# Gated cross attention and FFN on one core: the row means of rows 2 to 7 take another way to their place along the free axis, and the statistics of a row are computed at another point of VectorE's order

## The chip, the cores and the metric

The kernel runs on one core of one Trainium2 chip. The metric is the device time of one execution in microseconds, from first to last instruction with what lies around them. The kernel before took 591.9 us (median of three executions, 591.7 to 592.33).

## The reference, cut to what matters

```python
# x, ctx: (8, 256, 1024) f32; gate_w, up_w: (2752, 1024); down_w: (1024, 2752), values on the fp8 grid
def _layernorm(x, eps=1e-05):
    m = jnp.mean(x, axis=-1, keepdims=True); v = jnp.var(x, axis=-1, keepdims=True)
    return (x - m) / jnp.sqrt(v + eps)

def _L0_xattn_ref(key, value, query):              # key = value = ctx, query = layernorm(x)
    sim = jnp.einsum('ncs,nds->ncd', key, query) * KC ** (-0.5)
    sim = softmax(sim, axis=1)                     # over the keys
    return jnp.einsum('ncd,nds->ncs', sim, value)

def _L0_ffn_ref(x, ...):                           # each linear rounds its input to fp8 e4m3 first
    hidden = silu(fq_linear(x, gate_w)) * fq_linear(x, up_w)
    return fq_linear(hidden, down_w)

x = x + tanh(g_xattn) * _L0_xattn_ref(ctx, ctx, _layernorm(x))
x = x + tanh(g_ffn) * _L0_ffn_ref(_layernorm(x), ...)
```

The dimension names of the printed code are those of the original. In the kernel x is handled as 8 batch rows of 256 x 1024. For each batch row it forms the scores from x minus its mean, transposed, and the transposed context; a softmax whose scale carries the reciprocal standard deviation; and the product with the context.

## The kernel before

A "row" below is one of the 8 batch rows: 256 positions, held as two tiles of 128 partitions (t = 0, 1) by 1024 values. All FFN weights stay in SBUF once loaded. The work is a software pipeline over rows. While TensorE does the FFN of row b, the attention of row a = b + 1 is threaded between its steps, and the quantised input of row a's FFN is made at the end of row b.

**TensorE** (`row`, L641) goes through eleven pairs p of 128-wide blocks of the inner dimension. For each it runs a gate product and an up product (`product`, L558; 16 matmuls of 128x256 at L573 for a full pair). Before the up product of p = 3 it transposes the two blocks of means of row a (`transpose_means`, L474, matmuls at L480). Before the up product of p = 4 it computes the scores (`scores`, L503, matmuls at L485), and around p = 5 and 6 it applies the probabilities (L517). Then come the 88 matmuls of the down projection (L586), whose four results g = 0 to 3 are complete after half, three quarters and all of that phase (0 and 1 together).

**VectorE** (`row`, L940) has its order written out by hand. For each p it does `hidden_product` (L817), `hidden_exponent` (L832), `hidden_range` (L838), `hidden_add` (L843), `hidden_subtract` (L853) and `hidden_clip` (L858). TensorE's gate product of pair p waits for `hidden_product` of pair p - 2 (L567). With row a threaded in: `ln1_stats(a, t)` at p = 0 and 1 (L710, L714, L719, and at L732 the mean of every position spread along 128 columns of the tile `means`), `norm1` and `centre(a, 0)` at p = 2, `centre(a, 1)` at p = 3 (L768, the transposed x in the tile `xT` minus the transposed means in PSUM), then the softmax parts at p = 4, the residual and the statistics of the second norm at p = 6. At the end of the row it quantises the four pieces j of row a's FFN input (`row_add` L869, `row_subtract` L878, `row_clip` L884); the last of these frees `xT`, since the tile z lies in it. Then the four `residual2` (L891) add the down projection to x.

**SyncE** (`row`, L265) issues nearly all transfers on one queue, in program order: the loads of x for row b + 2, once row b - 1 has been stored; the transposed context and the context, once scores and attention of row b + 1 are done; the four transposes of the quantised input (`turn_q`); the load of transposed x for row b + 2 into `xT` (L217); the stores of row b (L229), each after its `residual2`. At the opening, x of row 2 is loaded once the last piece of the down weights has landed (L253), and right behind it xT, the transposed context and the context of row 2. **GpSimd** issues the weight loads and takes the power -1/2 of each variance (L309). **ScalarE** has silu (L393), the exponentials and the scaled copies of x (L369, L374).

The first two rows (`opening(a)`) are handled apart: their means are transposed on TensorE in both kernels. Rows 2 to 6 of TensorE and the powers of GpSimd are hardware loops; everything else is unrolled.

Of the kernel before, what the change touches and what calls it, by code (L numbers as in the profile page):

```python
# [40 lines left out]
def gated_xattn_ffn(nc, x, x_t, ctx, ctx_t, scalars, gate_main, gate_tail, up_main, up_tail,  # L41
# [5 lines left out]
    with es:  # L47
# [3 lines left out]
        def ps(name):  # L51
            return es.enter_context(nc.psum_tensor(name, [P, 512], f32))
# [52 lines left out]
        den = sb("den", [P, TT], f32)  # L105
        rden = sb("rden", [P, TT], f32)

        ps_gate = [ps("ps_gate0"), ps("ps_gate1")]
        ps_up = [ps("ps_up0"), ps("ps_up1")]
        ps_down = [ps("ps_down0"), ps("ps_down1")]  # L110
# [25 lines left out]
        s_rstd = sem("rstd_ready")  # L136
        s_copied = sem("means_copied")
        s_mean = sem("means_transposed")
        s_turned = sem("row0_context_transposed")
        s_ctxt_row0 = [sem(f"row0_ctxT_written{h}") for h in range(2)]  # L140
        s_xturned = sem("row0_x_transposed")
# [32 lines left out]
        def opening(a):  # L174
            return isinstance(a, int) and a < 2
# [35 lines left out]
        @block.sync  # L211
        def _(sp):
            def load_x(a, t, landed):
                sp.dma_start(xs[a % NX][:, t, :], x[a, t * P:(t + 1) * P, :]).then_inc(landed, 16)

            def load_xt(a, to, landed):
                sp.dma_start(to[:, :, :], x_t[a, :, :, :]).then_inc(landed, 16)  # L217

            def load_ctxt(a, to, landed):
                for h in range(2):  # L220
                    ks = slice(4 * h, 4 * h + 4)
                    sp.dma_start(to[:, ks, :], ctx_t[a, :, ks, :]).then_inc(landed[h], 16)

            def load_ctx(a, to, landed):
                sp.dma_start(to[:, :, :], ctx[a, :, :].rearrange("(t p) n -> p t n", p=P)).then_inc(landed, 16)

            def store(b, t):
                sp.wait_ge(s_out, NG * b + HALVES * (t + 1))
                sp.dma_start(out[b, t * P:(t + 1) * P, :], xs[b % NX][:, t, :]).then_inc(s_store[t], 16)  # L229

            def store_half(b, g):
                t, h = divmod(g, HALVES)
                sp.wait_ge(s_out, NG * b + g + 1)
                sp.dma_start(out[b, t * P:(t + 1) * P, h * 512:(h + 1) * 512],
                             xs[b % NX][:, t, h * 512:(h + 1) * 512]).then_inc(s_store[t], 16)

            def turn_q(a, j):
                w, t = divmod(j, TT)
                sp.wait_ge((s_gate, s_up)[w], PAIRS * a)
                sp.wait_ge(s_q, NJ * a + j + 1)  # L240
                sp.dma_start_transpose(qT[:, w, :, t * P:(t + 1) * P], qrow[:, j % 2, :]).then_inc(s_qt[j], 16)

            load_x(0, 0, s_x_first[0][0])
            for t in range(TT):
                sp.dma_start(ctx_sb[:, t, :], ctx[0, t * P:(t + 1) * P, :]).then_inc(s_ctx_row0[t], 16)
            load_x(0, 1, s_x_first[0][1])
            for t in range(TT):
                load_x(1, t, s_x_first[1][t])
            load_xt(1, xT_row1, s_xt_row1)
            load_ctxt(1, ctxT_row1, s_ctxt_row1)  # L250
            load_ctx(1, ctx_row1, s_ctx_row1)

            sp.wait_ge(s_wd[last_piece], 32)  # L253
            for t in range(TT):
                load_x(2, t, s_x[t])
            sp.wait_ge(s_q, 2 * NJ)
            load_xt(2, xT, s_xt)
            sp.wait_ge(s_score, 2 * TT)
            load_ctxt(2, ctxT, s_ctxt)
            sp.wait_ge(s_att, 2 * NG)  # L260
            load_ctx(2, ctx_sb, s_ctx)
            for t in range(TT):
                store(0, t)

            def row(b):  # L265
                for t in range(TT):
                    sp.wait_ge(s_store[t], 16 * b)
                    sp.wait_ge(s_x[t], 16 * b)
                    load_x(b + 2, t, s_x[t])
                sp.wait_ge(s_score, TT * (b + 2))  # L270
                load_ctxt(b + 2, ctxT, s_ctxt)
                sp.wait_ge(s_att, NG * (b + 2))
                load_ctx(b + 2, ctx_sb, s_ctx)
                for j in range(NJ):
                    turn_q(b + 1, j)
                load_xt(b + 2, xT, s_xt)
                for t in range(TT):
                    store(b, t)

            for b in range(1, BATCH - 2):  # L280
                row(b)
            for j in range(NJ):
                turn_q(BATCH - 1, j)
            for t in range(TT):
                store(BATCH - 2, t)
            for g in range(NG):
                store_half(BATCH - 1, g)
            for t in range(TT):
                sp.wait_ge(s_store[t], 16 * (BATCH - 1 + HALVES))
# [154 lines left out]
        def _(pe):  # L444
# [29 lines left out]
            def transpose_means(a):  # L474

                pe.wait_ge(s_copied, TT * a + TT)
                if not opening(a):
                    pe.wait_ge(s_out, NG * (a - 1))
                for t in range(TT):
                    m = pe.transpose(mean_bank(a)[:, t * P:(t + 1) * P], means[:, t, :], ident[:, :])  # L480
                m.then_inc(s_mean, 1)
# [20 lines left out]

            def scores(a):  # L503
                landed = s_ctxt_row1 if group(a) else s_ctxt
                for t in range(TT):
                    for k in range(KD):
                        if t == 0 and k % 4 == 0:
                            pe.wait_ge(s_centred, NG * a + k // 4 + 1)
                            pe.wait_ge(landed[k // 4], 16 if group(a) else 16 * a - 16)
                        if t == 1 and k == 0:  # L510
                            pe.wait_ge(s_centred, NG * a + NG)
                        score_step(a, t, k)
# [128 lines left out]
            def row(b, following):  # L641
                a = b + 1
                for p in range(PAIRS):
                    product(b, p, 0)
                    if following:
                        if p == 3:
                            transpose_means(a)
                        if p == 4:
                            scores(a)
                        if p == 6:  # L650
                            attend(a, 2)
                            attend(a, 3)
                    product(b, p, 1)
                    if following:
                        if p == 5:
                            attend(a, 0)
                            attend(a, 1)

                down(b, (0, 1))
                if following:  # L660
                    pe.wait_ge(s_x1, NG * a + NG)
                down(b, (2,))
                down(b, (3,))
# [7 lines left out]
        def _(dve):  # L671
# [56 lines left out]
            def ln1_moments(a, t):  # L728
                need(row_at["sums", t])
                need(aggregate(a, t))  # L730
                variance(a, t)
                dve.tensor_scalar(means[:, t, :], ident[:, :], 0.0, mv[group(a)][:, t:t + 1, 0], ALU.mult, ALU.add)\  # L732
                    .then_inc(s_copied, 1)

            def ln1_stats(a, t, i):
                ln1_sums(a, t, i)
# [5 lines left out]
                return mark(dve.tensor_scalar(srstd[group(a)][:, :], rstd[group(a)][:, :], SCORE_SCALE, None, ALU.mult))  # L742

            def mean_of(a, t):
                return mean_bank(a)[:, t * P:(t + 1) * P].rearrange("p (o n) -> p o n", o=1).to_broadcast([P, 4, P])

            def centre_row0(t):
                dve.wait_ge(s_mean_row0, t + 1)
# [8 lines left out]
            def centre(a, t):  # L757
                at = xT_row1 if group(a) else xT

                if t == 0:  # L760
                    dve.wait_ge(s_mean, a)
                    if group(a):
                        dve.wait_ge(s_xt_row1, 16)
                    else:
                        dve.wait_ge(s_xt, 16 * a - 16)
                for h in range(2):
                    v = at[:, 4 * h:4 * h + 4, t * P:(t + 1) * P]
                    dve.tensor_tensor(v, v, mean_of(a, t), ALU.subtract).then_inc(s_centred, 1)  # L768
# [171 lines left out]
            def row(b, i, following):  # L940
# [8 lines left out]
                for p in range(PAIRS):  # L949
# [23 lines left out]
                        if p in (5, 6):  # L973
                            norm2(1, p - 5)
                    if attends:
                        if p in (0, 1):
                            ln1_stats(a, p, n)
                        if p in (2, 3):
                            centre(a, p - 2)
                        if p == 6:  # L980
                            for t in range(TT):
                                norm2(a, t)
                        if p == 4:
                            for t in range(TT):
                                normalise(a, t)
# [14 lines left out]
                if following:  # L1000
# [8 lines left out]
                    row_clip(2)  # L1009
                    row_subtract(a, 3)  # L1010
                    row_clip(3)
                for g in range(NG):
                    residual2(b, g, i)

# [42 lines left out]
```

## Time and profile before

| | |
|---|---|
| median of three executions | 591.9 us |
| profiled execution, its time | 591.6 us |
| profiled execution, its span | 589.5 us |
| granted TensorE clock | 1.0 of full speed |
| TensorE matmuls (PE) | 579.7 us busy, 98% |
| VectorE (DVE) | 479.6 us busy, 81% |
| ScalarE (ACT) | 174.1 us busy, 30% |
| GpSimd (POOL) | 43.5 us busy, 7% |
| DMA | 63.43 MB, mean 108 GB/s |

All times of a view are microseconds from the start of the span of the one profiled execution. Busy shares are averages over the whole span; they don't tell which engine sets the end of a stage. For that the chain of waits is read: it starts at the last instruction and goes back at each step to what released it. In the views PE is TensorE's matmuls, PEld its weight loads, DVE VectorE, ACT ScalarE, POOL GpSimd, and SPq SyncE's queue. Matmuls are pipelined, so a matmul's duration is longer than the time by which it moves the next one.

### The profile page before, as it was taken

Reading aid. Unit: us, or ns where it says so; the run is one execution under the profiler, and the core shown is the slowest. Engines: PE = TensorE matmul, PEld = TensorE weight load, DVE = VectorE, ACT = ScalarE, POOL = GpSimd, SP = SyncE. Lnnn points to the kernel's source line nnn. Section 1 sums busy time; section 2 is a strip of 40 time slices with the busy share of each in tenths; the row PEclk is TensorE's granted clock in tenths of the full one; section 3 lists DMA queues with packets and bytes.
Section 4 is the critical chain, followed back from the end, with each engine's and each line's share of the span. In section 5 each row is a group of like instructions: output and inputs, shape, how many; then the busy total and the mean of one; then the engine's idle time right before and its main releaser. Section 6 shows DMA issues by size and latency. Waiting matters only on the chain.

```text
span 589.5 us, 10058 instructions
## 1 busy us (share of the span) xinstructions
PE 579.7 (98%) x4031; PEld 421.3 (71%) x4048; DVE 479.6 (81%) x1047; ACT 174.1 (30%) x219; POOL 43.5 (7%) x73
## 2 busy tenths in 40 slices
PE   7999999999999999999999999999999999999997
PEld 7658865886748776587756868478674886748863
DVE  4998996878988689796897879977899778986861
ACT  2084145131431324223431224312153131431210
POOL 3452100100001000010000100000000100000000
PEclk9999999999999999999999999999999999999999
DMA  8999998832045220532117221180212500040001
GB/s 308 272 212 213 211 213 185 334 134 73 1 93 192 73 72 19 131 136 71 71 23 190 72 72 71 36 236 27 86 42 54 160 0 0 1 107 37 1 1 71
DMA packets 41677, 63.43 MB, mean 108 GB/s; under 512 B 29040, under 2 KB 29040, under 8 KB 40496
## 3 DMA queue, kind: packets, MB, share of 16 engines
q1 hardware_dynamic: 35456, 46.14, 25.4%
q0 software_dynamic: 6048, 16.91, 14.6%
q8 instruction: 16, 0.26, 0.2%
q14 instruction: 13, 0.11, 0.0%
q10 hardware_dynamic: 144, 0.00, 0.0%
HBM read 65.28 MB, written 8.39 MB: 125 GB/s over the span
## 4 chain that ended last, share of the span: by engine, by line
PE 88%; DMA 8%; DVE 3%; issue 1%; POOL 0%
PE ps_up L573 22%; PE ps_gate L573 22%; PE ps_down L586 12%; PE ps_misc L586 12%; PE ps_misc L485 9%; PE ps_misc L517 7%; DMA w_down<-down_main 7%; PE ps_gate L578 1%; DMA x_row<-x 1%; DVE w_down L869 1%; PE ps_gate L517 1%; PE ps_up L517 1%; DVE xT L753 0%; DVE qrow L878 0%; DVE stats L710 0%
## 5 line engine op out<-in xcount | busy, mean ns | idle before, releaser
L573 PE MATMUL ps_gate<-qT,w_gate 128*128 128x256 bf16 x1344 | 161.3, 273 | 0.3 <-issue 0.3
L573 PE MATMUL ps_up<-qT,w_up 128*128 128x256 bf16 x1344 | 161.1, 273 | 0.2 <-ACT qT L384 0.2
L573 PEld LDWEIGHTS ps_gate<-qT,w_gate 128*128 128x128 bf16 x1344 | 131.2, 98 | 21.2 <-issue 4.5
L573 PEld LDWEIGHTS ps_up<-qT,w_up 128*128 128x128 bf16 x1344 | 130.6, 98 | 21.2 <-issue 5.0
L393 ACT ACTIVATE act_sb<-ps_gate,fac 128x512 f32<-128x512 f32 x80 | 54.7, 686 | 253.6 <-DVE hq L858 150.8
L817 DVE SCALAR_TENSOR_TENSOR act_sb<-ps_up,fac,act_sb 128x512 f32<-128x512 f32 x80 | 59.8, 748 | 40.0 <-PE ps_up L573 35.0
L586 PE MATMUL ps_misc<-w_down,hq 128*128 128x512 bf16 x344 | 80.1, 379 | 0.4
L586 PE MATMUL ps_down<-w_down,hq 128*128 128x512 bf16 x343 | 78.8, 379 | 1.2 <-DMA w_down<-down_main 0.7
L586 PEld LDWEIGHTS ps_misc<-w_down,hq 128*128 128x128 bf16 x352 | 34.4, 98 | 41.6
L586 PEld LDWEIGHTS ps_down<-w_down,hq 128*128 128x128 bf16 x352 | 34.2, 98 | 40.1 <-issue 1.2
L843 DVE SCALAR_TENSOR_TENSOR act_sb<-hmag,act_sb 128x512 f32<-128x512 bf16 x88 | 60.3, 685 | 0.9
L853 DVE SCALAR_TENSOR_TENSOR hq<-hmag,act_sb 128x512 bf16<-128x512 bf16 x88 | 59.9, 680 | 0.0
L309 POOL TENSOR_TENSOR rstd<-veps,nhalf 128x1 f32<-128x1 f32 x32 | 24.4, 763 | 442.6 <-DVE veps L719 442.6
L485 PE MATMUL ps_misc<-ctxT,xT 128*128 128x256 f32 x224 | 50.0, 380 | 0.7 <-ACT ctxT L354 0.3
L369 ACT ACTIVATE zmag<-x_row,nm2r,rs2r 128x1024 bf16<-128x1024 f32 x28 | 34.6, 1238 | 51.8 <-DVE qrow L884 51.4
L710 DVE BATCH_NORM_STATS2 stats<-x_row 128x6 f32<-128x512 f32 x64 | 41.0, 682 | 7.0 <-DMA x_row<-x 6.5
L485 PEld LDWEIGHTS ps_misc<-ctxT,xT 128*128 128x128 f32 x224 | 41.6, 190 | 6.9 <-DVE xT L753 1.3
L517 PE MATMUL ps_misc<-ctx_sb,qrow 128*128 128x512 f32 x96 | 43.2, 593 | 0.0
L832 DVE TENSOR_SCALAR hmag<-act_sb 128x512 uint16<-128x512 uint16 x88 | 36.9, 419 | 0.3
L878 DVE SCALAR_TENSOR_TENSOR qrow<-zmag,xT 128x1024 bf16<-128x1024 bf16 x28 | 34.1, 1219 | 0.5 <-PE ps_up L554 0.2
L374 ACT ACTIVATE xT<-x_row,nm,rs 128x1024 f32<-128x1024 f32 x28 | 34.4, 1228 | 0.0
L869 DVE SCALAR_TENSOR_TENSOR xT<-zmag,xT 128x1024 f32<-128x1024 bf16 x28 | 34.1, 1217 | 0.2 <-issue 0.2
(103 smaller groups left out, 401.2 us busy)
## 6 DMA issues: line engine op xcount, KB each, us to landing
x_row<-x SPq DMA_DIRECT2D x16, 512.0 KB, 4.2
out<-x_row SPq DMA_DIRECT2D x14, 512.0 KB, 6.9
xT<-x_t SPq DMA_DIRECT2D x6, 1024.0 KB, 6.8
ctxT<-ctx_t SPq DMA_DIRECT2D x12, 512.0 KB, 4.7
ctx_sb<-ctx SPq DMA_DIRECT2D x6, 1024.0 KB, 4.9
w_gate<-gate_main POOLq DMA_DIRECT2D x10, 512.0 KB, 18.6
w_up<-up_main POOLq DMA_DIRECT2D x10, 512.0 KB, 20.5
w_down<-down_main POOLq DMA_DIRECT2D x2, 1536.0 KB, 37.8
```

Of the source, the lines that this page charges most:

```text
L369: act.activation(zmag_slot(a, j), xs[i][:, t, :], ACT.Identity, bias=nm2r[:, t, w:w + 1], scale=rs2r[:, t, w:w + 1]).then_inc(s_zmag, 1)
L393: act.activation(act_sb[:, p % 2, :], ps_gate[p % 2][:, :], ACT.Silu, scale=fac[:, 2:3]).then_inc(s_silu, 1)
L485: m = pe.matmul(ps_misc[t][:, 0:SEQ], left[:, k, t * P:(t + 1) * P], right[:, k, :], start=(k == 0), stop=(k == KD - 1))
L517: m = pe.matmul(attend_bank(a, g)[:, :], probs_of(a)[:, t, c * P:(c + 1) * P], right[:, t, h * 512:(h + 1) * 512], start=(t == 0), stop=(t ...
L573: m = pe.matmul(bank[p % 2][:, i * SEQ:(i + 1) * SEQ], wt[:, p, k, i * P:(i + 1) * P], qT[:, w, k, :], start=(k == 0), stop=(k == KD - 1))
L586: m = pe.matmul(down_bank(b, g)[:, :], hq[:, k, t * P:(t + 1) * P], w_down[:, k, h * 512:(h + 1) * 512], start=(k == 0), stop=(k == KI - 1))
L710: n = mark(dve.bn_stats(stats[group(a)][:, t, h, :], xs[i][:, t, h * 512:(h + 1) * 512]))
L817: dve.scalar_tensor_tensor(out=v, in0=ps_up[p % 2][:, :], scalar=fac[:, 3:4], in1=v, op0=ALU.mult, op1=ALU.mult).then_inc(s_h, 1)
L832: at["exponent"] = mark(dve.tensor_scalar(hmag[:, p % 2, :].bitcast(u16), high, 0x7F80, 0x0040, ALU.bitwise_and, ALU.bitwise_or))
L843: at["sum"] = mark(dve.scalar_tensor_tensor(out=v, in0=hmag[:, p % 2, :], scalar=ROUND, in1=v, op0=ALU.mult, op1=ALU.add))
L853: at["rounded"] = mark(dve.scalar_tensor_tensor(out=hq_pair(p), in0=hmag[:, p % 2, :], scalar=-ROUND, in1=act_sb[:, p % 2, :], op0=ALU.mul ...
L869: row_at["sum", j] = mark(dve.scalar_tensor_tensor(out=v, in0=zmag_slot(a, j), scalar=1.5 * MIN_NORMAL * ROUND, in1=v, op0=ALU.max, op1=AL ...
```

## The change

- **Means.** For a = 2 to 7 TensorE no longer transposes the means and VectorE no longer spreads them. SyncE stores the 256 means of the row from the tile `mv0` to a new DRAM tensor `mean_rows` (4-byte elements), waits for that store, and loads the 256 values as one line into all 128 partitions of `means`. `centre` reads its means from SBUF instead of PSUM and waits for that load.
- **Statistics.** `ln1_stats` of row b + 2 runs on VectorE at the end of row b, between the last `row_clip` and the first `residual2`; before, it ran at p = 0 and 1 of row b + 1.
- **Waits.** TensorE's wait for `residual2` of row a - 2 moves from `transpose_means` (p = 3) to the head of `scores` (p = 4).
- **SyncE's order.** `turn_means(b + 2)` stands between the load of transposed x and the stores of row b. For a = 2 it stands behind the context load and ahead of the stores of row 0.

```diff
+            def turn_means(a):
+                sp.wait_ge(s_var, 2 * TT * a + TT)
+                sp.dma_start(mean_rows[a, :].rearrange("(t p) -> p t", p=P), mv[0][:, :, 0],
+                             allow_slow_non_contiguous=True).then_inc(s_mean_out, 16)
+                sp.wait_ge(s_mean_out, 16 * (a - 1))
+                sp.dma_start(means[:, :, :].rearrange("p t n -> p (t n)"),
+                             mean_rows[a:a + 1, :].to_broadcast([P, SEQ])).then_inc(s_mean_in, 16)
...
             load_ctx(2, ctx_sb, s_ctx)
+            turn_means(2)
             for t in range(TT):
                 store(0, t)
...
                 load_xt(b + 2, xT, s_xt)
+                turn_means(b + 2)
                 for t in range(TT):
                     store(b, t)
...
             def scores(a):
                 landed = s_ctxt_row1 if group(a) else s_ctxt
+                if not opening(a):
+                    pe.wait_ge(s_out, NG * (a - 1))
...
                     if following:
-                        if p == 3:
-                            transpose_means(a)
                         if p == 4:
                             scores(a)
...
-                dve.tensor_scalar(means[:, t, :], ident[:, :], 0.0, mv[group(a)][:, t:t + 1, 0], ALU.mult, ALU.add)\
-                    .then_inc(s_copied, 1)
+                if opening(a):
+                    dve.tensor_scalar(means[:, t, :], ident[:, :], 0.0, mv[group(a)][:, t:t + 1, 0], ALU.mult, ALU.add)\
+                        .then_inc(s_copied, 1)
...
                 if t == 0:
-                    dve.wait_ge(s_mean, a)
                     if group(a):
+                        dve.wait_ge(s_mean, 1)
                         dve.wait_ge(s_xt_row1, 16)
                     else:
+                        dve.wait_ge(s_mean_in, 16 * a - 16)
                         dve.wait_ge(s_xt, 16 * a - 16)
...
                     if attends:
-                        if p in (0, 1):
-                            ln1_stats(a, p, n)
...
                     row_clip(3)
+                if b + 2 < BATCH:
+                    for t in range(TT):
+                        ln1_stats(b + 2, t, (i + 2) % NX)
                 for g in range(NG):
                     residual2(b, g, i)
```

## Rows read from the trace of the kernel before

**Rows 1.** Page, part 1 (busy us, share, instructions) and part 4 (chain by engine)
```profile
PE 579.7 (98%) x4031; PEld 421.3 (71%) x4048; DVE 479.6 (81%) x1047; ACT 174.1 (30%) x219; POOL 43.5 (7%) x73
...
PE 88%; DMA 8%; DVE 3%; issue 1%; POOL 0%
```

**Rows 2.** Chain of waits in order of time, row 2: start us, us, what
```profile
182.51 1.75 PE ps_gate L573 x16
...
186.01 1.75 PE ps_gate L573 x16
187.97 1.75 PE ps_up L573 x16
...
191.47 6.91 PE ps_misc L485 x32
```

**Rows 3.** Chain of waits, the stretch 75 to 125 us (row 1)
```profile
111.74 1.75 PE ps_gate L573 x16
...
116.98 0.22 PE ps_misc L480 x2
...
120.69 4.32 PE ps_misc L485 x20
```

**Rows 4.** Groups of instructions by form: busy us, mean ns | idle before
```profile
L480 PE MATMUL ps_misc<-ident,means 128*128 128x128 f32 x12 | 2.3, 273 | 0.0
```

**Rows 5.** Timeline of VectorE, rows 1 to 2: start us, us, engine, instruction [idle before]
```profile
171.77 0.43 DVE L884 TENSOR_SCALAR qrow<-qrow 128x1024 bf16<-128x1024 bf16 x1
172.23 1.41 DVE L891 SCALAR_TENSOR_TENSOR x_row<-ps_down,fac,x_row 128x512 f32<-128x512 f32 x2
...
179.13 0.75 DVE L817 SCALAR_TENSOR_TENSOR act_sb<-ps_up,fac,act_sb 128x512 f32<-128x512 f32 x1 [2.81 <-PE ps_up L573]
...
180.58 1.28 DVE L710 BATCH_NORM_STATS2 stats<-x_row 128x6 f32<-128x512 f32 x2
...
182.21 0.28 DVE L732 TENSOR_SCALAR means<-ident,mv 128x128 f32<-128x128 f32 x1
...
189.50 1.27 DVE L768 TENSOR_TENSOR xT<-xT,ps_misc 128x512 f32<-128x512 f32 x2
```

**Rows 6.** Timeline of SyncE's queue, end of row 1
```profile
173.56 0.57 SPq L217 DMA_DIRECT2D xT<-x_t  x1
```

**Rows 7.** DMA issues from 173.5 to 174.1 us: KB each, us to landing
```profile
xT<-x_t SPq DMA_DIRECT2D x1, 1024.0 KB, 6.7
```

**Rows 8.** Timeline of VectorE, rows 0 to 1
```profile
98.68 0.43 DVE L884 TENSOR_SCALAR qrow<-qrow 128x1024 bf16<-128x1024 bf16 x1
...
104.15 1.41 DVE L891 SCALAR_TENSOR_TENSOR x_row<-ps_down,fac,x_row 128x512 f32<-128x512 f32 x2 [5.04 <-PE ps_down L586]
...
108.36 0.75 DVE L817 SCALAR_TENSOR_TENSOR act_sb<-ps_up,fac,act_sb 128x512 f32<-128x512 f32 x1 [1.49 <-PE ps_up L573]
...
118.73 1.28 DVE L768 TENSOR_TENSOR xT<-xT,ps_misc 128x512 f32<-128x512 f32 x2
```

**Rows 9.** Timeline of SyncE's queue, end of row 0
```profile
100.59 0.81 SPq L214 DMA_DIRECT2D x_row<-x  x2
...
102.97 0.47 SPq L225 DMA_DIRECT2D ctx_sb<-ctx  x1
```

**Rows 10.** DMA issues by short windows between 100.5 and 106.3 us
```profile
x_row<-x SPq DMA_DIRECT2D x1, 512.0 KB, 3.2
...
x_row<-x SPq DMA_DIRECT2D x1, 512.0 KB, 4.1
...
ctx_sb<-ctx SPq DMA_DIRECT2D x1, 1024.0 KB, 11.9
...
out<-x_row SPq DMA_DIRECT2D x1, 512.0 KB, 10.5
```

**Rows 11.** Page, part 6: DMA issues, KB each, median us to landing
```profile
out<-x_row SPq DMA_DIRECT2D x4, 256.0 KB, 2.0
...
sc<-scalars ACTq DMA_DIRECT2D x1, 4.0 KB, 5.1
```

More of the change, by code:

```diff
@@ L106, in gated_xattn_ffn @@
         rden = sb("rden", [P, TT], f32)
+        mean_rows = nc.dram_tensor("mean_rows", (BATCH, SEQ), f32, kind="Internal").ap()
         ps_gate = [ps("ps_gate0"), ps("ps_gate1")]
@@ L138, in gated_xattn_ffn @@
         s_mean = sem("means_transposed")
+        s_mean_out = sem("means_in_dram")
+        s_mean_in = sem("means_loaded")
         s_turned = sem("row0_context_transposed")
@@ L476, in transpose_means @@
                 pe.wait_ge(s_copied, TT * a + TT)
-                if not opening(a):
-                    pe.wait_ge(s_out, NG * (a - 1))
                 for t in range(TT):
@@ L744, in mean_of @@
             def mean_of(a, t):
-                return mean_bank(a)[:, t * P:(t + 1) * P].rearrange("p (o n) -> p o n", o=1).to_broadcast([P, 4, P])
+                mean = mean_bank(a)[:, t * P:(t + 1) * P] if group(a) else means[:, t, :]
+                return mean.rearrange("p (o n) -> p o n", o=1).to_broadcast([P, 4, P])
             def centre_row0(t):
```

## The prediction

> **What bounds the kernel now.** I read the page first, then the chain of waits, then the timelines of the two places that the change touches. The page shows TensorE busy for 98% of the span and 88% of the chain on it [rows 1]; VectorE's 81% is large, but what counts is whether TensorE ever waits for it. The chain in order of time answers that: through rows 1 to 7 it is an unbroken run of matmul pieces. A product of 16 matmuls takes 1.75 us, the next begins where it ends, and one row follows the other without a wait for VectorE, ScalarE or a DMA. So in the steady rows only what leaves TensorE's own stream shortens the kernel, and VectorE's work counts only if it becomes late enough to stop TensorE.
>
> **TensorE, the term that pays.** The change takes two f32 transposes out of the stream in each of six rows (b = 1 to 6). In row 1 the chain gives the pair 0.22 us [rows 3]. In row 2 the gate product of p = 3 starts at 186.01 and the up product behind the transposes at 187.97, 1.96 us for a step that takes 1.75 us elsewhere: 0.21 us [rows 2]. The other four rows repeat this. I take 0.215 us, and 6 x 0.215 = 1.3 us. From above the removal could be worth the whole busy time of the group, 2.3 us for the twelve [rows 4], if the stream lost all of it; the chain's pitch says no, as the ends of these matmuls overlap with the next product. From below it is worth nothing if a new wait eats it, which is the rest of this text. The wait for `residual2` moves to the scores; what it waits for was done a third of a row earlier, so it stays free.
>
> **VectorE, steady rows.** Before, a tile's statistics take from 180.58 to 182.21 = 1.63 us and the spread of its mean about 0.2 us more [rows 5]. The change drops the spread (12 times, 2.3 us in all, hidden) and moves 2 x 1.63 = 3.3 us to the end of the row. There the last `row_clip` ends at 172.20 and the four `residual2` begin at 172.23 [rows 5]. With 3.3 us between them they begin at 175.5, when all four down results are ready or just so (the last is released about 175.5). Two of them take 1.4 us, four about 2.7 us, so they end at 178.2. The next `hidden_product` can't start before TensorE's up product at 179.13, since VectorE sits idle for 2.81 us before it [rows 5]. The whole move fits, with 0.9 us over, and even without that cover the gate product of p = 2 at 182.51 [rows 2] needs that `hidden_product` only by then, which leaves 2.6 us more. Cost: 0. In return p = 0 and 1 lose about 3.7 us of VectorE work, and `centre(a, 0)` comes about 1.3 us earlier than 189.50. TensorE wasn't waiting for it, so this gains nothing by itself.
>
> **The way of the means, steady rows.** SyncE has issued the load of transposed x at 173.56 [rows 6] and then waits for the variances, ready at 175.5. Ahead on the queue is 1 MB that lands at 173.56 + 6.7 = 180.3 [rows 7], and I take it that the small store lands behind it. Only then is the broadcast load issued. No row shows a store of 4-byte pieces or a broadcast of 1 KB lines. The nearest rows are the stores of 256 KB in an empty queue, 2.0 us, and the broadcast of the scalars at cold start, 5.1 us [rows 11]; 0 is no possible lower end for a trip to DRAM, and the worst end is that of a store behind other traffic, 10.5 us [rows 10]. I take 1 us beyond the queue for the store and 2.5 us for the load, as the 256 KB store is the nearest: loaded at about 184. The subtraction wants it at 188.2. The real deadline is the scores at 191.47 - 0.2 = 191.3 [rows 2], less 0.65 us for the first half of the subtraction: 190.6. That is over 6 us of slack. At 5.1 us for both it is 180.3 + 10.2 = 190.5, still just in time. At 10.5 us each from the issue it is 196.5 and costs 5.9 us in each row, 35 us in all.
>
> The stores of row b now stand behind the wait for the store of the means, so they go out at about 181 to 182 instead of 174. Behind them are the loads of x for row b + 2, which move from 181.6 to some 189; these are now needed at the end of that row, 50 us later, and the transposed context that follows isn't issued before 198. Cost: 0. The transposes of the quantised input stand ahead of `turn_means` and don't move.
>
> **The opening, where it is tight.** Row 2's statistics move to the end of row 0, and there its x isn't loaded yet. Before, VectorE ends `row_clip` at 99.11 and then idles 5.04 us until the down results at 104.15 [rows 8]. The two tiles of x are issued at 100.59 and, half of the pair's 0.81 us later, 101.0 [rows 9] and take 3.2 and 4.1 us [rows 10]: landed at 103.8 and 105.1. So VectorE waits for a DMA: statistics of tile 0 from 103.85 to 105.5, of tile 1 to 107.1, `residual2` to 109.9, against about 106.9 before. `hidden_product` of p = 0 starts at 109.9 instead of 108.36 [rows 8] and ends at 110.7. TensorE wants it for the gate product of p = 2 at 111.74 [rows 3]. It is hidden with 1.0 us to spare; p = 0 and 1 then have 3.7 us less on VectorE, and at p = 2 it is back on time.
>
> The store of the means of row 2 is issued at 107.1, behind 4 MB of loads of which the last, the context issued at 102.97 [rows 9], lands 11.9 us later [rows 10], at 114.9. With 1 and 2.5 us as above the means are in at about 118.4. VectorE would come to the subtraction at 117.4 instead of 118.73 [rows 8]. The scores want its first half at 120.69 - 0.2 = 120.5 [rows 3], so the deadline is 119.8. That leaves 1.4 us, the smallest slack on this way. At 5.1 us for the load alone it is 115.9 + 5.1 = 121.0, and TensorE stops for 1.2 us, once. With the store of row 0 no longer sharing the queue the context may land a little sooner, which I leave out.
>
> What the order on the queue does is told by the landings: x at 103.8 and 105.1, the context at 114.9, and the store issued at about 105.6 at 116.1 [rows 9, 10], each in its order of issue, though a store of this kind takes 2.0 us in an empty queue [rows 11]. The Trainium skill's page "DMA: Bandwidth & Descriptors", section "Queues, rings and completion order", says that a transfer's semaphore write lands only after every earlier write of that DMA engine. By that the signal of the tiny store can't overtake the 4 MB, and the trace's landings agree. The same page, "Anatomy of one DMA", gives about 2.0 us of fixed cost to a transfer and says that waiting for a receipt from DRAM is most of it. Counted twice behind 114.9 that would be 118.9, still inside the deadline, and the sum would stay at -1.3 us.
>
> **Sum.** -1.3 us (TensorE) + 0 (VectorE) + 0 (means, steady) + 0 (opening) = -1.3 us. The profiled execution goes from a span of 589.5 to 588.2 and from 591.6 to 590.3 us; the median of the runs lies 0.3 us above that execution, so 591.9 - 1.3 = 590.6 us. A measurement of this kernel tells about 0.2%, 1.2 us, from no change, so the forecast lies just beyond that line.
>
> **Rivals.**
> 1. The means of row 2 come late, in the opening only. For it: 1.4 us of slack against a price known only between 2.0 and 5.1 us, behind 4 MB. Against it: the nearest row is the short one. It costs between 0 and about 1.4 us: 590.9 to 592.0 us, taken as 591.6. Chance 17%.
> 2. The way over DRAM is slow in every row: 4-byte pieces, a wait and a second trip. It decides from 10.3 us behind the xT load (190.6 - 180.3) for both trips; from there each us costs 6 us, and with the worst end it is 591.9 + 35 - 1.3 = 625 us; at 1 us past the deadline 596.6 us. It is the one that ends slower. For it: no row shows such a transfer. Against it: the slack is twice what the nearest rows ask for. Chance 8%.
> 3. The two transposes are worth less than the pitch says (the matmul stream keeps part of the gap at the place of p = 3, or the new waits at the scores put a gap there): gain 0.5 to 1.1 us, 591.1 us. Chance 12%.
> 4. VectorE gains more than I say: it is unloaded at p = 0 to 3, where it runs densest. Against it: TensorE never waits for it before. It would have to show as a row shorter than 70.5 us: 590.0 or less. Chance 5%.
>
> **How the numbers follow.** The forecast has 58%. It lies so near to the 1.2 us line that it gives faster in four of five of its cases. Faster: 0.58 x 0.8 + 0.05, and a little from the mild end of rival 1: 0.52. Slower: rival 2 and an unforeseen remainder: 0.10. Within 0.2%: 0.38. The range goes from 590.0 (the transposes worth some more than their pitch) to 592.2 (rival 1 at its worst and the spread of the runs).
>
> **What would show it.** Right: no L480 on `ps_misc`, the up product of p = 3 starting 1.75 us after its gate product, rows repeating after 70.56 us instead of 191.47 - 120.69 = 70.78 [rows 2, 3], `residual2` starting about 3.3 us after the last `row_clip` and `hidden_product` of p = 0 still released by TensorE. In the opening: VectorE waiting for x around 99.1 to 103.8, and the subtraction near 118. Wrong: TensorE idle before the scores with VectorE's subtraction as its releaser (rivals 1 and 2, told apart by whether it is in row 1 alone), idle before the gate product of p = 2, or a gap left at p = 3.

## The result: 603.8 us, 2% slower, and the profile after

The changed kernel took 603.8 us (median of four executions, 601.5 to 605.4) against 591.8 for the kernel before on the same chip: ratio 1.020, 95% interval 1.017 to 1.023. Forecast were 590.6 us and a range to 592.2. It went the way of rival 2: the trip of the means over DRAM is slow in every row. More than half of the loss, though, fell in row 1, the place of rival 1.

The page of the changed kernel, parts 1, 2 and 4, answers [rows 1]. The profiled execution took 602.6 us with a span of 600.5.

```profile
PE 583.5 (97%) x4019; PEld 422.5 (70%) x4036; DVE 479.8 (80%) x1035; ACT 174.3 (29%) x219; POOL 37.8 (6%) x73
...
PEclk9999999989999999999999999999999999999999
...
PE 60%; DVE 21%; DMA 13%; issue 4%; ACT 1%; DVEq 0%
PE ps_up L587 18%; PE ps_gate L587 16%; DMA mean_rows<-mv 9%; PE ps_misc L497 7%; PE ps_misc L531 7%; PE ps_misc L600 5%; PE ps_down L600 5%; DMA means<-mean_rows 4%; DVE qrow L893 4%; DVE xT L884 3%; DVE stats L722 2%; DVE hq L868 2%; DVE xT L783 2%; DVE act_sb L832 1%; DVE qrow L899 1%
```

TensorE still looks busy for 97% of the span, yet its share of the chain fell from 88% to 60%. What took the place is, in each of rows 2 to 6, a chain of quantisation on VectorE, the store of the means (9% in all) and their load (4%). This is why the busy share isn't the thing to read: one wait of a microsecond a row moves it by a point and the chain by a quarter.

The chain in order of time, rows 1 and 2, answers [rows 2, 3]:

```profile
119.00 1.75 PE ps_gate L587 x16
120.75 4.43 issue
125.17 8.83 PE ps_misc L497 x32
...
176.93 1.23 DVE qrow L893
181.89 11.18 DMA mean_rows<-mv
193.09 4.05 DMA means<-mean_rows
201.06 1.22 DVE xT L783 x2
202.32 3.72 PE ps_misc L497 x16
```

In row 1 TensorE is idle for 4.43 us ahead of the scores, and the scores then take 8.83 us. The chain puts this wait down to "issue", but VectorE's timeline below shows what it is: the first half of the subtraction ends at about 125.1, and the scores start at 125.17. In row 2 the store takes 11.18 us from issue to landing and the load 4.05.

VectorE's timeline, answering [rows 5, 8]; the bracket is the idle time before and its releaser:

```profile
104.19 1.29 DVE L722 BATCH_NORM_STATS2 stats<-x_row 128x6 f32<-128x512 f32 x2 [4.33 <-DMA x_row<-x]
...
107.57 1.41 DVE L906 SCALAR_TENSOR_TENSOR x_row<-ps_down,fac,x_row 128x512 f32<-128x512 f32 x2
...
110.21 0.74 DVE L832 SCALAR_TENSOR_TENSOR act_sb<-ps_up,fac,act_sb 128x512 f32<-128x512 f32 x1
...
124.38 1.29 DVE L783 TENSOR_TENSOR xT<-xT,means 128x512 f32<-128x512 f32 x2 [6.60 <-DMA means<-mean_rows]
...
178.52 1.28 DVE L722 BATCH_NORM_STATS2 stats<-x_row 128x6 f32<-128x512 f32 x2
...
181.89 1.41 DVE L906 SCALAR_TENSOR_TENSOR x_row<-ps_down,fac,x_row 128x512 f32<-128x512 f32 x2
...
185.53 0.75 DVE L832 SCALAR_TENSOR_TENSOR act_sb<-ps_up,fac,act_sb 128x512 f32<-128x512 f32 x1 [0.91 <-PE ps_up L587]
...
197.16 1.29 DVE L783 TENSOR_TENSOR xT<-xT,means 128x512 f32<-128x512 f32 x2 [2.48 <-DMA means<-mean_rows]
...
200.98 1.29 DVE L783 TENSOR_TENSOR xT<-xT,means 128x512 f32<-128x512 f32 x2
```

The moved statistics behave as forecast: 3.37 us in row 1, `residual2` right behind, and VectorE still idles 0.91 us for TensorE before `hidden_product` of p = 0. The means are what comes late: 6.60 us of waiting in row 1 and 2.48 in row 2.

TensorE's timeline in rows 2 and 4, with the gate product of p = 4 and the scores of either tile:

```profile
195.74 1.91 PE L587 MATMUL ps_gate<-qT,w_gate 128*128 128x256 bf16 x16
197.99 3.71 PE L497 MATMUL ps_misc<-ctxT,xT 128*128 128x256 f32 x16 [0.34 <-DVE xT L783]
202.32 3.72 PE L497 MATMUL ps_misc<-ctxT,xT 128*128 128x256 f32 x16 [0.61 <-DVE xT L783]
...
341.96 3.62 PE L497 MATMUL ps_misc<-ctxT,xT 128*128 128x256 f32 x16
345.83 3.72 PE L497 MATMUL ps_misc<-ctxT,xT 128*128 128x256 f32 x16 [0.26 <-DVE xT L783]
```

Where the time went, by the starts of the gate product of p = 4 in rows 1 to 6 (118.83, 195.74, 267.77, 340.21, 411.29 and 483.11 in TensorE's timeline): the steps are 76.91, 72.03, 72.44, 71.08 and 71.82 us where a row without any stall takes 70.56, as in the kernel without the trip below (`e2_no_turning`). The excess is 6.35 us for row 1 and 1.47, 1.88, 0.52 and 1.26 us for rows 2 to 5, 11.5 us together. Row 1 is thus over half of the loss of this execution, 600.5 - 588.2 = 12.3 us of span against that kernel.

The 6.35 us are 4.43 of idle time, 1.76 by which the scores are longer (8.83 us from first start to last end, where `e6_packed_early` below shows 7.07 without a gap), and 0.16 of overlap with the product before, which a gap takes away. Windows over the changed kernel: us, busy us (and instructions) of each engine, granted clock, DMA share and GB/s.

```profile
124.00:126.00 2.00, 0.83 (x4) 0.72 (x5) 1.62 (x3) 0.00 (x0) 0.00 (x0) 0.95 0.97 395
126.00:128.00 2.00, 2.00 (x6) 1.65 (x5) 2.00 (x6) 0.00 (x0) 0.00 (x0) 0.50 0.72 205
128.00:130.00 2.00, 2.00 (x8) 1.63 (x8) 2.00 (x5) 1.81 (x2) 0.00 (x0) 0.70 0.85 258
130.00:132.00 2.00, 2.00 (x11) 1.77 (x10) 0.67 (x3) 0.81 (x3) 0.00 (x0) 1.00 0.28 107
```

Behind the idle time the granted clock falls to 0.50, the lower of its two levels (1.2 against 2.4 GHz): TensorE is busy throughout but has 6 score matmuls in those 2 us where it has 11 at full clock. The gaps of 0.3 to 0.7 us in rows 2 to 6 bring no such fall: the windows around them show 1.00.

### The profile page after: what moved, and what is told of

Same layout as the page of the kernel before. It is cut to its first block, busy times and chain, and to the rows that moved or that the text cites. A ratio compares the mean times of both kernels' runs of the same rounds, so it can differ in the third digit from the quotient of the medians.

```text
span 600.5 us, 10028 instructions
## 1 busy us (share of the span) xinstructions
PE 583.5 (97%) x4019; PEld 422.5 (70%) x4036; DVE 479.8 (80%) x1035; ACT 174.3 (29%) x219; POOL 37.8 (6%) x73
## 4 chain that ended last, share of the span: by engine, by line
PE 60%; DVE 21%; DMA 13%; issue 4%; ACT 1%; DVEq 0%
PE ps_up L587 18%; PE ps_gate L587 16%; DMA mean_rows<-mv 9%; PE ps_misc L497 7%; PE ps_misc L531 7%; PE ps_misc L600 5%; PE ps_down L600 5%; DMA means<-mean_rows 4%; DVE qrow L893 4%; DVE xT L884 3%; DVE stats L722 2%; DVE hq L868 2%; DVE xT L783 2%; DVE act_sb L832 1%; DVE qrow L899 1%
## 5 line engine op out<-in xcount | busy, mean ns | idle before, releaser
L497 PE MATMUL ps_misc<-ctxT,xT 128*128 128x256 f32 x224 | 53.6, 394 | 8.0 <-issue 4.4
L722 DVE BATCH_NORM_STATS2 stats<-x_row 128x6 f32<-128x512 f32 x64 | 41.0, 683 | 11.9 <-DMA x_row<-x 11.4
L323 POOL TENSOR_TENSOR rstd<-veps,nhalf 128x1 f32<-128x1 f32 x32 | 18.7, 584 | 459.3 <-DVE veps L731 459.3
```

The lines of the kernel that those rows point to most:

```text
L497: m = pe.matmul(ps_misc[t][:, 0:SEQ], left[:, k, t * P:(t + 1) * P], right[:, k, :], start=(k == 0), stop=(k == KD - 1))
L722: n = mark(dve.bn_stats(stats[group(a)][:, t, h, :], xs[i][:, t, h * 512:(h + 1) * 512]))
```

## The experiments

Two theories stand at the start. **Q**: the store is slow because of what is ahead of it on the queue, 1 MB in a steady row; in row 1 4 MB were issued ahead, of which x, 1 MB, had landed before the statistics could start. **P**: the store is slow by itself, with two kinds: each piece costs (P1), or pieces that are neighbours in DRAM hold each other up (P2). Beside these stands the question whether the way of the means is all of it.

**The statistics alone** (`e1_stats_only`): the kernel before, with this edit.

```diff
-                        if p in (0, 1):
-                            ln1_stats(a, p, n)
...
                     row_clip(3)
+                if b + 2 < BATCH:
+                    for t in range(TT):
+                        ln1_stats(b + 2, t, (i + 2) % NX)
                 for g in range(NG):
```

> The kernel before with one part of the change: the statistics of row b + 2 stand at the end of row b, the means still go over TensorE. Theory A (all of the loss comes from the way of the means over DRAM): VectorE has room at the row's end, so 591.8 us within 0.2%, with the wait for x of row 2 (some 4.3 us of VectorE at 99 us) hidden. Theory B (the moved statistics make VectorE late, and the late DRAM load is only what the trace shows last): 593 us or more, with TensorE idle before the gate product of p = 2 or before the scores.

Measured: 591.7 us, ratio 1.0001 (0.9991 to 1.0010). VectorE waits 5.08 us for x of row 2 and begins `hidden_product` of row 1 at 110.68, and TensorE doesn't wait for it. Theory B falls: the move is free, though it gains nothing either.

**No turning** (`e2_no_turning`): the changed kernel without the two transfers and the wait for them.

```diff
-            turn_means(2)
...
-                turn_means(b + 2)
...
-                        dve.wait_ge(s_mean_in, 16 * a - 16)
```

> The changed kernel without any turning of the means of rows 2 to 7: no store, no load, and centre subtracts what the opening left in the tile. It leaves the right means out and shows what the change would give if the trip were free. Theory A: the prediction's term is right, 591.8 - 1.3 = 590.5 us, and the loss of 12 us is the trip alone. Theory B (something else in the change costs): above 592 us.

Measured: 590.3 us, ratio 0.9978 (0.9969 to 0.9988), span 588.2. The removed transposes are worth the 1.3 us of the sum. The chain of this kernel at the place of [rows 3]:

```profile
115.31 1.75 PE ps_gate L585 x16
117.05 1.75 PE ps_up L585 x16
118.80 1.75 PE ps_gate L585 x16
120.55 6.91 PE ps_misc L495 x32
```

The up product of p = 3 now starts 1.74 us after its gate product. So the whole loss, 603.8 - 590.3 = 13.5 us, is the trip with the wait for it. (It is a difference of medians, and the changed kernel alone spreads over 3.9 us.)

**The store first** (`e3_store_first`): for rows 3 to 7 the store is issued ahead of the load of transposed x. `turn_means` is split in two for this: `store_means` (its wait and the store) and `spread_means` (the wait for the store and the load).

```diff
+                store_means(b + 2)
                 load_xt(b + 2, xT, s_xt)
-                turn_means(b + 2)
+                spread_means(b + 2)
```

> The changed kernel with the store of the means ahead of the load of transposed x in rows 3 to 7 (the opening as in the change); the broadcast load stays behind it. Theory Q (the store is slow because it stands behind 1 MB on the same queue): it lands 2 to 3 us after its issue, the load is in some 9 us after the statistics, no stall in rows 2 to 6, about 596.5 us with the 6.3 us of row 1 left. Theory P (256 pieces of 4 bytes are slow by themselves, about 5 to 7 us whatever is ahead): it lands 6 to 8 us after its issue, still 3 to 4 us sooner than behind the load, so the stalls of rows 2 to 6 go as well; the two are told apart by the landing time, 2 to 3 against 6 to 8 us, and not by the total.

Measured: 601.1 us, ratio 1.016 (1.014 to 1.018). Both theories had expected the stalls of rows 2 to 6 to go and the time to fall to about 596.5; both missed, and the landing lies outside the 6 to 8 us of theory P as well. SyncE's queue, rows 1 to 2:

```profile
180.52 0.38 SPq L249 DMA_DIRECT2D mean_rows<-mv  x1
180.95 0.46 SPq L221 DMA_DIRECT2D xT<-x_t  x1
189.47 0.34 SPq L254 DMA_DIRECT2D means<-mean_rows  x1
```

The DMA issues of that stretch, KB and us to landing, of the transposed x issued at 180.95 and of the means:

```profile
xT<-x_t SPq DMA_DIRECT2D x1, 1024.0 KB, 13.6
...
means<-mean_rows SPq DMA_DIRECT2D x1, 128.0 KB, 6.9
```

The store has no load ahead of it, only the last transpose of the quantised input (issued at 178.5, landed 3.1 us later, so some 1 us of it is left), and still takes 189.47 - 180.52 = 8.95 us. Theory Q falls. And what it doesn't wait for itself it does to others: the load of transposed x behind it lands after 13.6 us instead of 5.4, and the broadcast load, behind that, after 6.9. The 2.2 us by which the store finished earlier were given back at the next place of the queue.

So the new order itself bought little. By the same steps as above, rows 2 to 5 exceed 70.56 us by 4.6 us together, where the changed kernel has 5.1. Row 1, whose code is the same in both, exceeds it by 5.19 instead of 6.35, mostly because its store happened to land 1 us sooner after its issue (11.4 us against 12.4). TensorE's timeline in row 1:

```profile
123.80 8.83 PE L501 MATMUL ps_misc<-ctxT,xT 128*128 128x256 f32 x32 [3.26 <-issue]
```

After 3.26 us of idle time the scores are as long as after 4.43: the lower clock cost 1.76 us again.

**Probes** (`e4_probes`, `e8_probes`): the kernel before, with unused transfers of a constant tile, issued by SyncE in an empty queue and waited for one by one, two of a form in each row (`take_probe` first waits for the context to land).

```diff
                 load_ctx(b + 2, ctx_sb, s_ctx)
+                take_probe(b)
                 for j in range(NJ):
```

> The kernel before, with transfers that nothing uses, issued by SyncE one at a time (each waited for before the next) in a stretch where its queue is empty, two alike in each row. Row 1: 256 pieces of 4 bytes, the form of the change. Row 2: 128 pieces of 4 bytes. Row 3: 128 pieces of 16 bytes. Row 4: a broadcast load of one line of 256 bytes to 128 partitions. Row 5: 256 pieces of 4 bytes, each 512 bytes from the next in DRAM. Theory Q: all stores land within 2 to 3 us, like the 2.0 us of a 256 KB store, and the load within 2 to 3 us. Theory P1 (each small piece costs time on its engine): 6 to 8 us for 256 pieces, half of that beyond a fixed 2 us for 128 of either size, and spacing changes nothing. Theory P2 (neighbouring small writes to one stretch of DRAM hold each other up): the spaced store of row 5 lands in 2 to 3 us, the dense one of row 1 in 6 to 8 us.

> The kernel before, with unused stores issued one at a time in an empty queue, two alike in each row. Row 1: 128 pieces of 8 bytes, dense in DRAM. Row 2: 256 pieces of 4 bytes, dense, each pair of a partition side by side. Row 3: 128 pieces of 4 bytes, 16 bytes apart. Row 4: 128 pieces of 4 bytes, 64 bytes apart. Row 5: 128 pieces of 4 bytes, 8 bytes apart. If what counts is how many pieces share a small stretch of DRAM, the landing falls from 8 us in row 2 over rows 5 and 3 to 2 us in row 4. If what counts is the size of a piece beside its neighbour, rows 1 and 4 are at 2 us and rows 2, 3 and 5 at 8 us.

Landings of the two of each form, from the DMA issues in a window around each:

| pieces | size | start to start in DRAM | us to landing |
|---|---|---|---|
| 256 (the change's form) | 4 bytes | 4 bytes | 8.3, 9.6 |
| 256 (a partition's two side by side) | 4 | 4 | 7.2, 7.5 |
| 128 | 4 | 4 | 8.1, 8.6 |
| 128 | 4 | 8 | 3.2, 3.6 |
| 128 | 8 | 8 | 2.8, 3.5 |
| 128 | 4 | 16 | 1.4, 2.1 |
| 128 | 16 | 16 | 1.4, 1.8 |
| 128 | 4 | 64 | 1.4, 1.4 |
| 256 | 4 | 512 | 1.9, 1.8 |
| 128 (load, one line of x to all partitions) | 256 | | 2.9, 2.8 |

The page of the first of the two kernels groups them by size (the four of 1 KB are the dense and the spaced form together):

```profile
probe<-ident SPq DMA_DIRECT2D x4, 1.0 KB, 5.1
probe<-ident SPq DMA_DIRECT2D x2, 0.5 KB, 8.3
probe<-ident SPq DMA_DIRECT2D x2, 2.0 KB, 1.6
```

The bytes don't decide: 2 KB land in 1.6 us and 0.5 KB in 8.3. The count of pieces hardly counts (128 or 256 dense ones: 8.1 and 8.3), the size of a piece hardly either (4 or 8 bytes, 8 apart: 3.2 and 2.8). The four forms of 128 pieces of 4 bytes read the same column of the same tile and differ in nothing but the step in DRAM. What sets the time is how near the pieces lie in DRAM: 7 to 10 us at 4 bytes, about 3 at 8, and 1.4 to 2.1 from 16 on. P1 falls, P2 holds in the form "how many pieces share a small stretch". Why neighbours hold each other up wasn't tested.

The Trainium skill's page "DMA: Bandwidth & Descriptors", section "Specifications", says that pieces below 512 bytes make the DMA engine read, modify and write. By that rule all nine stores of the table are of the same slow kind; the table parts them by a factor of six. A read and write back of a stretch that neighbours share would fit their waiting for one another, which no run here shows; the size alone predicts nothing here.

**Spaced pieces in place** (`e7_spaced`): the changed kernel with the same 256 pieces of 4 bytes, 512 bytes apart (`mean_rows` is 128 times as large for this). It leaves out the reading back of the means.

```diff
-                sp.dma_start(mean_rows[a, :].rearrange("(t p) -> p t", p=P), mv[0][:, :, 0],
+                sp.dma_start(mean_rows[a, :].rearrange("(p t c) -> p t c", t=TT, c=P)[:, :, 0], mv[0][:, :, 0],
...
-                             mean_rows[a:a + 1, :].to_broadcast([P, SEQ])).then_inc(s_mean_in, 16)
+                             x[a, 0:1, 0:SEQ].to_broadcast([P, SEQ])).then_inc(s_mean_in, 16)
```

> The changed kernel with its 256 pieces of 4 bytes kept, but each 512 bytes from the next in DRAM; the broadcast load reads a line of x instead, so the means are not the right ones, with the same waits and bytes. Theory P2 (neighbours in DRAM are what is slow): the store lands 1 to 2 us behind what is ahead of it, as in the probe, and the time is that of the packed pairs, 590.5 to 592.5 us. Theory P1 (the count of pieces is what is slow): 600 us or more.

Measured: 590.3 us, ratio 0.9976 (0.9967 to 0.9986). The same number of pieces, bytes, waits and places in the queue: a median landing of 3.7 us instead of 10.7, and all 13.5 us are back. Its load, from a line of x, took 3.0 us where the one from `mean_rows` takes 4.5, so this kernel had 1.5 us more to spare than one that reads its own means. The next two runs, which read their means, show that this isn't what brought the time back in rows 2 to 6.

**Packed pairs** (`e5_packed_pairs`): the means are read back again. The two means of a partition lie side by side in SBUF and in DRAM; `centre` reads the line with a step of two.

```diff
-        mv = [sb(f"mv{i}", [P, TT, 2], f32) for i in range(2)]
+        mv = [sb(f"mv{i}", [P, 2, TT], f32) for i in range(2)]
...
-                sp.dma_start(mean_rows[a, :].rearrange("(t p) -> p t", p=P), mv[0][:, :, 0],
+                sp.dma_start(mean_rows[a, :].rearrange("(p t) -> p t", p=P), mv[0][:, 0, :],
...
+                turned = means[:, :, :].rearrange("p t n -> p (t n)").rearrange("p (n t) -> p t n", t=TT)
+                mean = mean_bank(a)[:, t * P:(t + 1) * P] if group(a) else turned[:, t, :]
```

> The changed kernel with the two means of a partition next to each other in the tile and in DRAM, so that the store has 128 pieces of 8 bytes instead of 256 of 4; centre reads them back with a step of two. Theory P2 (only 4-byte pieces next to each other in DRAM are slow, as the probes showed for 4 against 16 bytes): the store lands about 1 to 2 us behind what is ahead of it, rows 2 to 6 stall no more, row 1 still does by 0 to 2 us as its store stands behind 4 MB: 590.5 to 592.5 us. Theory N (8 bytes next to each other are as slow as 4): it lands 7 us or more behind, and the time stays near 600 us.

Measured: 591.4 us, ratio 0.9997 (0.9988 to 1.0007), inside the expected range. The store lands after a median of 5.0 us; in row 1, behind the context load, it takes 8.0. Rows 2 to 6 have no stall. Row 1 has this left, in TensorE's timeline:

```profile
118.66 1.91 PE L587 MATMUL ps_gate<-qT,w_gate 128*128 128x256 bf16 x16
120.80 3.69 PE L497 MATMUL ps_misc<-ctxT,xT 128*128 128x256 f32 x16 [0.23 <-issue]
125.16 3.07 PE L497 MATMUL ps_misc<-ctxT,xT 128*128 128x256 f32 x13 [0.67 <-DVE xT L784]
```

This is rival 1 alone, at its own price: one stall in the opening that eats the gain. The store is no longer to blame for it. The context lands at 103.0 + 11.9 = 114.9 and the store at 115.5, within the 1 us that the prediction gave it; the load then takes 4.5 us instead of 2.5, so the means are in at 120.0, past the deadline of 119.8.

**Packed pairs, row 2's means early** (`e6_packed_early`): as before, and in the opening

```diff
             load_xt(2, xT, s_xt)
+            turn_means(2)
             sp.wait_ge(s_score, 2 * TT)
...
             load_ctx(2, ctx_sb, s_ctx)
-            turn_means(2)
```

> As the packed pairs, and for row 2 alone the store and the broadcast load of the means stand right behind the load of transposed x, ahead of the transposed context and the context. If the sum of the prediction is right apart from the price of the store, no stall is left: 590.3 us, the time that the kernel without any turning had, 0.2% below the kernel before. If holding the two context loads back until 108 us costs, TensorE waits for them before the scores of row 1: 591 us or more.

Measured: 590.4 us (11 executions, 590.2 to 590.5), ratio 0.9979 (0.9970 to 0.9988), span 588.1. SyncE's queue at the end of row 0:

```profile
107.32 0.33 SPq L249 DMA_DIRECT2D mean_rows<-mv  x1
110.51 0.33 SPq L252 DMA_DIRECT2D means<-mean_rows  x1
```

TensorE's timeline in row 1:

```profile
118.48 1.91 PE L587 MATMUL ps_gate<-qT,w_gate 128*128 128x256 bf16 x16
120.23 7.07 PE L497 MATMUL ps_misc<-ctxT,xT 128*128 128x256 f32 x32
```

The store lands after 3.2 us, the load is in by 115.6, and the scores run without a gap. Holding the context loads back to 111 costs nothing. This version does all of the work, takes 1.2 us less than the kernel before and 13 less than the changed one, and has the time that the kernel without any turning had.

## Why the prediction was wrong, by its steps

- **TensorE, -1.3 us: right.** The kernels without the stall took 590.3 (no turning), 590.4 and 590.3 us; forecast were 590.6.
- **VectorE, 0: right.** 591.7 us with the statistics moved alone. The numbers in the opening came out within 0.4 us of the working: statistics from 104.19 (103.85 forecast), `hidden_product` at 110.21 (109.9).
- **The stores and the loads of x and of the transposed context behind `turn_means`, 0: right.** Even in the changed kernel, where the slow store moves the loads of x to 198.5, no steady row has a wait for them.
- **The store's price, "1 us beyond the queue": the step that failed.** In row 2 transposed x landed at 179.97 + 5.4 = 185.4 and the store at 193.1, 7.7 us later instead of 1. I had taken a 256 KB store as the nearest row and so assumed that a transfer of 1 KB can't be slower than one of 256. The bytes are not the price here; the layout in DRAM is. The load's 2.5 us were 4.1 to 4.7, the smaller part of the miss. The two errors are (7.7 - 1) + (4.05 - 2.5) = 8.3 us. The slack of 6.6 us had to hold them, and got 1.3 us more because transposed x landed after 5.4 us instead of 6.7. In row 1 it is the same step: the context landed at 103.2 + 11.9 = 115.1, the store 4.9 us behind it instead of 1, and the load took 4.4. The means were in at 124.3 instead of 118.4, 4.5 us past the deadline of 119.8.
- **The deadline, 190.6: 1 us too kind.** I counted only the first half of the first tile. `centre(a, 1)` follows `centre(a, 0)` by 3.82 us (197.16 to 200.98), since a whole p of hidden work stands between them, and ends 5.1 us after the start of the first; TensorE wants it 3.46 us after the start of the scores. So the means must be in by 5.1 - 3.46 = 1.6 us before the scores, not 0.65: 189.6 in the terms of the working. In row 2 of the changed kernel the scores were due at 195.74 + 1.75 = 197.5 and the means were in at 197.1: 0.3 us past the deadline of the prediction, 1.3 past the one for the second tile, and the row lost 1.47. The other rows show it too: in rows 4 and 6 (scores from 341.96 and 484.86) the first tile runs without a gap and the second has one of 0.26 and 0.28 us.
- **Rival 2: right in place, too small in chance.** Its decision point, 10.3 us for both trips behind the xT load, was met with 7.7 + 4.05 = 11.75. It got 8% because its price was argued from rows of another kind of transfer. Of its worst end, 10.5 us each from the issue, the store reached its part (9.5 to 12.4) and the load didn't (4.1 to 4.7). In rows 2 to 5 the excess stayed at 0.5 to 1.9 us, since the trip overshot the deadline only a little.
- **Rival 1: right too, and hidden under rival 2.** With the store mended it shows alone and costs about 1.1 us (591.4 against 590.3); with the slow store it was 6.35 us, far above its price of at most 1.4, of which 1.76 is the clock that fell behind a gap of 4.43 us. That second payment stands nowhere in the prediction: a stall was priced at its length.

The order on the queue was told rightly but used for too little: the trace of the store-first version shows that the transfer behind the slow store waits with it (13.6 us against 5.4). The store did land behind what was issued ahead of it: at 193.1 behind 185.4 in row 2, at 119.9 behind 115.1 in row 1. The 2.0 us that the prediction quotes from "Anatomy of one DMA" of the Trainium skill's page "DMA: Bandwidth & Descriptors" are given there for transfers issued by GpSimd; these are SyncE's. Counted twice they made 118.9 us in row 1, and 124.3 was measured.

## What to carry to other kernels

Before a small transposing transfer is put on a path with a deadline, look at the layout of its pieces in DRAM: 4-byte pieces side by side took 8 us for 512 bytes, the same pieces 16 bytes apart 1.4 to 2.1. When no row of the trace shows such a transfer, its price is unknown, not that of a larger one, and the chance of the rival that rests on it has to be as wide as that. Where two tiles are prepared one after the other, work out the deadline for the last one as well; and count a stall of several us on TensorE at more than its length (1.76 us more behind gaps of 3.26 and 4.43 us, nothing behind gaps up to 0.74).

## What the runs showed of the hardware that was not expected

- The time of a scattered store to DRAM hangs on the distance between its pieces and hardly on their count or size: 8.1 us (128 pieces, 4 bytes apart), 3.2 (8 apart), 1.4 (16 and 64 apart), each the first of two.
- A slow store holds up a load issued behind it on the same queue by its own time: 13.6 us for 1 MB against 5.4.
- A broadcast load of 128 lines of 1 KB took 4.1 to 4.7 us from a DRAM line just written (5.1 in the opening of `e6_packed_early`), 3.0 from a line of x. Whether that is the fresh write or the place in DRAM stays open.
- After 4.43 us without work TensorE's granted clock was at 0.50 in the next matmuls (126 to 128 us) and back at 1.00 by 130 us, which cost 1.76 us more. After 3.26 us (`e3_store_first`) it was at 0.51 from 126 to 128 us, at the same cost.
- The slow store also varies: 9.5 to 12.4 us over six landings in one execution, and the changed kernel spreads over 3.9 us between executions, where the packed pairs spread over 1.4 (`e5_packed_pairs`) and 0.4 (`e6_packed_early`).
